# Regrouping VectorE's FFN activation operations inside the step loop of a fused attention and FFN kernel

### What does this kernel compute?

```python
def reference(x, Wq, Wk, Wv, Wo, q_norm_w, k_norm_w, w_gating, w_linear):   # x: 4 x 512 x 256, f32
    xn = _layernorm(x, axis=-1)
    return x + attn(xn) + ffn(xn)

def attn(h):                                # 32 heads, 4 KV heads, head size 128
    q, k, v = h @ Wq, h @ Wk, h @ Wv        # per head
    q, k = rope(rms_norm(q, q_norm_w)), rope(rms_norm(k, k_norm_w))
    p = softmax(where(causal, q @ k.T * HD ** -0.5, min))
    return concat(p @ v) @ Wo

def ffn(h):                                 # hidden size 1024, E4M3 operands, bf16 results
    gate, up = _qdot(h, w_gating[0]), _qdot(h, w_gating[1])
    return _qdot(gelu(gate) * up, w_linear)
```

### What does the change do?

Five of the six operations move. In the step after the gate product, `act_first` parts 0, 1 and 2 now stand together behind `pT_low(t - 1, 1)`; parts 1 and 2 stood one step later, ahead of `masked_min(t, 0)` and of `pT_low(t - 1, 0)`. In the following step `act_second` parts 0 and 1 stand together at the same place; part 0 stood ahead of `masked_min(t, 2)`. `act_second` part 2 stays, and `wf_magic` (weights, early steps) goes behind the group. The operations themselves, the waits and the other engines are the same.

```diff
                 pT_low(t - 2, 3)
-                act_first_at(t - 3, 1)
                 act_second_at(t - 4, 2)
                 masked_min(t, 0)
 ...
                 layernorm(t + 4, 0)
-                act_first_at(t - 3, 2)
                 pT_low(t - 1, 0)
                 layernorm(t + 3, 1)
-                act_second_at(t - 3, 0)
 ...
                 pT_low(t - 1, 1)
-                wf_magic_at(t)
+                act_second_at(t - 3, 0)
                 act_second_at(t - 3, 1)
                 act_first_at(t - 2, 0)
+                act_first_at(t - 2, 1)
+                act_first_at(t - 2, 2)
+                wf_magic_at(t)
                 slot_low(at_step.get(t))
                 pT_low(t - 1, 2)
```

### What did one profiled run look like?

How to read it: one execution, slowest core, us unless ns; L and a number is a source line. 1 busy time by engine, 2 the same in 40 slices (tenths; PEclk the granted TensorE clock), 3 DMA queues, 4 the chain that set the end, 5 groups by cost and what they waited for, 6 DMA issues and landing times.

```text
span 1179.5 us, 27065 instructions
## 1 busy us (share of the span) xinstructions
PE 1137.4 (96%) x7456; PEld 1015.8 (86%) x7456; DVE 1010.4 (86%) x2814; ACT 938.4 (80%) x3398; POOL 739.8 (63%) x938
## 2 busy tenths in 40 slices
PE   5789999999999999999999999999999999999997
PEld 4568888898888899999888899999988888988896
DVE  4899988878999978787899997888689999899983
ACT  5677888878888878977888887887788887788873
POOL 4788877767776645654666664665566665565641
PEclk9899999999999999999999999999999999999999
DMA  3663434544232142443322142253422213222111
GB/s 114 204 219 124 173 120 147 179 126 148 91 106 93 63 153 69 146 138 108 109 73 99 31 140 82 91 156 105 126 72 79 93 63 99 90 64 72 42 39 36
DMA packets 79361, 126.27 MB, mean 107 GB/s; under 512 B 5840, under 2 KB 49872, under 8 KB 74352
## 3 DMA queue, kind: packets, MB, share of 16 engines
q1 hardware_dynamic: 78176, 122.31, 31.8%
q10 hardware_dynamic: 816, 1.57, 0.4%
q0 software_dynamic: 224, 0.66, 0.3%
HBM read 87.82 MB, written 36.70 MB: 106 GB/s over the span
## 4 chain that ended last, share of the span: by engine, by line
PE 82%; DVE 10%; issue 3%; ACT 3%; DMA 1%; POOL 0%; DVEq 0%; SPq 0%; ACTq 0%
PE bank_t L677 10%; PE bank_o L548 6%; PE bank_o L546 6%; PE bank_o L547 6%; PE bank_q L546 5%; PE bank_s L546 5%; PE bank_s L548 5%; PE bank_s L547 5%; PE bank_q L548 5%; PE bank_q L547 5%; PE bank_y L714 5%; PE bank_y L716 4%; PE bank_y L715 4%; PE bank_q L635 4%; PE bank_o L594 2%
## 5 line engine op out<-in xcount | busy, mean ns | idle before, releaser
L1456 POOL TENSOR_SCALAR probs<-probs,inv_sum 128x256 f32<-128x256 f32 (+3 forms) x512 | 285.1, 567 | 224.4 <-DVE inv_sum L889 224.3
L880 DVE CUSTOM_DVE_ANT_0 probs<-bank_s,maskf,q_scale 128x256 f32<-128x256 f32 (+3 forms) x512 | 277.5, 542 | 30.0 <-PE bank_s L659 29.0
L896 DVE TENSOR_TENSOR pT_lo<-bank_t,pT_hi 128x384 fp32r<-128x384 f32 (+2 forms) x512 | 231.6, 453 | 74.8 <-ACT pT_hi L1253 74.6
L1238 ACT ACTIVATE probs<-probs,exp_bias 128x256 f32<-128x256 f32 (+3 forms) x512 | 284.1, 559 | 5.0 <-DVE exp_bias L880 4.1
L1253 ACT ACTIVATE pT_hi<-bank_t 128x384 fp32r<-128x384 f32 (+2 forms) x512 | 208.8, 408 | 56.8 <-PE bank_t L677 56.7
L677 PE MATMUL bank_t<-idf,probs 128*128 128x128 f32 x1280 | 223.3, 273 | 3.6 <-POOL probs L1456 1.8
L1439 POOL TENSOR_TENSOR rope_a<-rope_a,rope_b 128x512 f32<-128x512 f32 x128 | 164.8, 1288 | 52.8 <-DVE rope_b L815 52.4
L1426 POOL TENSOR_TENSOR q_scale<-q_meansq,neg_half 128x4 f32<-128x4 f32 x128 | 131.0, 1023 | 64.8 <-DVE q_meansq L845 63.7
L714 PE MATMUL bank_y<-wo_sb,oT_hi 128*128 128x256 f32 x512 | 158.7, 310 | 4.0 <-DVE oT_lo L903 3.7
L677 PEld LDWEIGHTS bank_t<-idf,probs 128*128 128x128 f32 x1280 | 154.1, 140 | 7.2 <-issue 4.0
L546 PE MATMUL bank_s<-kt_ring,q_hi 128*128 128x256 f32 (+2 forms) x384 | 150.5, 392 | 1.3 <-DVE exp_bias L880 1.2
(11 more groups left out here) (212 smaller groups left out, 2917.2 us busy)
## 6 DMA issues: line engine op xcount, KB each, us to landing
wq_sb<-wq_split SPq DMA_DIRECT2D x24, 1024.0 KB, 5.2
wo_sb<-wo_split SPq DMA_DIRECT2D x96, 256.0 KB, 2.7
wq_split<-wq_sb SPq DMA_DIRECT2D x8, 1024.0 KB, 5.7
wo_split<-wo_sb SPq DMA_DIRECT2D x32, 256.0 KB, 2.2
kt_ring<-kt_split SPq DMA_DIRECT2D x15, 512.0 KB, 3.4
wkv<-wkv_split SPq DMA_DIRECT2D x6, 1024.0 KB, 5.9
v_cur<-v_split SPq DMA_DIRECT2D x15, 384.0 KB, 2.9
wo_raw<-in_wo SPq DMA_DIRECT2D x32, 128.0 KB, 2.5
```

What stands on the lines that cost most here:

```text
L880: dve.tensor_tensor_reduce(probs[:, r, tri(i)], bank_s[i % 2][:, 0:w], maskf[:, S - w:S], scale=q_scale[:, q % 2, i, n % 4:n % 4 + 1], sca ...
L896: dve.tensor_tensor(p_blocks(pT_lo, r, i, w), bank_t[i % 2][:, 0:w * P].rearrange("p (j t) -> p j t", t=P), p_blocks(pT_hi, r, i, w).bitca ...
L1238: act.activation(p, p, ACT.Exp, bias=exp_bias[:, n % 2, i:i + 1], scale=-1.0, accum_out=row_sum[:, n % 2, i:i + 1]).then_inc(exp_done[i], 1)
L1456: pool.tensor_scalar(p, p, inv_sum[:, n % 2, i:i + 1], 1.0, ALU.mult, ALU.mult).then_inc(probs_ready[i], 1)
```

### How long did it take before?

| what | us |
|---|---|
| median of the runs before | 1180.57 |
| profiled execution: its time, its span | 1181.34, 1179.5 |
| TensorE, VectorE, ScalarE, GpSimd busy in the span | 1137.4, 1010.4, 938.4, 739.8 |
| FFN stretch 560 to 690: TensorE, VectorE busy of 130.00 | 129.36, 122.80 |
| stretch without FFN 420 to 540: TensorE, VectorE busy of 120.00 | 120.00, 93.86 |
| chain that ended last, shares | TensorE 82%, VectorE 10%, issue 3%, ScalarE 3% |
| GpSimd's gate product (L1468) at 631.60 in the timeline | 1.17 |
| VectorE's two batch additions (L911) at 639.31 in the chain | 1.28 |

### What was predicted before the run?

TensorE was taken to bound most FFN steps, VectorE only those with batch additions. From 1180.57 us, 2.2 us at most there and about half a microsecond elsewhere, 2.6 in all, gave 1178.0 us, range 1174.5 to 1181.0.

### Did it help?

Change in run time: -0.46%.

The kernel with the regrouped operations takes 1175.04 us (median of 5 runs, 1174.14 to 1176.44) against 1180.57: a ratio of 0.9954 with a 95% interval of 0.9943 to 0.9965, or 5.5 us. The time lies inside the stated range, and the gain is twice the one that was worked out.

What follows compares the result with a forecast made beforehand.

Steps and rivals of the forecast that it cites:

- the three operations become fast: FFN blocks on VectorE: up product, exponent bits and scaling fall from medians to minima, saving 0.45 + 0.21 + 0.86 = 1.52 us per block.
- The 49 us: VectorE's total saving over all blocks if all three operations become fast: 32 x 1.52 us.
- little of VectorE's saved time reaches the end: Whole kernel: of VectorE's 49 us little shortens the run, 2.6 us in all, since TensorE has no room in ordinary steps.
- in ordinary steps TensorE has no room: FFN steps without batch additions: TensorE alone sets the pace at 8.37 us each, so freeing VectorE gains little there.
- about half a microsecond: Gain added for small delays elsewhere, outside the three pairs of steps with batch additions.
- the gain at the batch additions: Three pairs of FFN steps where the chain crosses to VectorE: 0.72 us at most from each.
- The term of 2.2 us: Sum over the three pairs of steps with batch additions, 3 x 0.72 us at most.
- the way to a slower end: Longer group delays third low part, inverse and rotation: 0.22 us in all 32 blocks, about 1187.6 us; chance of slower 0.09.

Runs made afterwards that it cites:

- one half of the change alone: Two runs against the kernel before: only the scaling moved, 1176.88 us; only the product with the up part and the exponent bits moved, 1176.79 us.
- The step of two in memory: Kernel before in its old order, with only the scaling reading and writing its 512 elements even ones first, then odd ones: 1188.26 us, ratio 1.0055.

### Why the direction was right and the size half of it

**The main cause.** The kernel gained 5.5 us (1180.57 to 1175.04), most of it because `q_low`, VectorE's low part of the transposed q, no longer comes late. Before, the scaling, an activation operation on VectorE, met GpSimd's gate product, took 1.13 us instead of 0.28, and held up `q_low` behind it, so that TensorE's next projection of q started 0.35 us late. Twelve ordinary FFN steps, counted from one output projection to the next, took 8.69 to 8.73 us and take 8.37 after: 4.19 us. Two runs show it from both sides. With `q_low` alone moved ahead of the scaling, and every activation operation at its old place, the kernel took 1172.52 us; with VectorE untouched and GpSimd's gate product moved behind the power of q, it took 1173.46 us. In both, these twelve steps took 8.37 us.

**Right: the three operations become fast.** The medians of the product with the up part, the exponent bits and the scaling were forecast to fall to the minima at a place where GpSimd waits. They fell from 868, 488 and 1133 ns to 425, 294 and 283. The 49 us that were worked out from this for VectorE were too many: the three together fell from 71.2 to 33.7 us over the span, 37.5 less. The sum gave the median to all 32 blocks, while the scaling, for one, had a mean of 889 ns, since it was not blocked in every block.

**Right: little of VectorE's saved time reaches the end.** Of these 37.5 us the kernel's time shows 5.5. VectorE's total work was not the limit: with `q_low` alone moved it was busy 1002.6 us and the kernel was faster than after the change, where VectorE was busy 988.5.

**Wrong: "in ordinary steps TensorE has no room".** This step failed. For all delays outside the steps with a batch addition the prediction had about half a microsecond, and the twelve ordinary steps alone gave 4.19. "No room" was read from two steps of 8.37 us each in the second batch, where every second block has no `q_low`. In the third and fourth batch almost every block had one, and the ordinary steps with it took 8.7. TensorE's busy time hid this: from 860 to 980 us it was busy 119.11 of 120, while seven steps there were 2.55 us longer in all than after the change. Three more steps in which a late `q_low` shares the delay with other work gave 1.23, two of them behind batch additions. The last FFN step gave 0.75; there the transposes of the probabilities, which had waited for another low part of VectorE, came 0.8 us sooner. That the stated range, 1174.5 to 1181.0, held the result near its lower end is luck in this respect: most of the gain came from steps in which the prediction saw none.

**Half right: the gain at the batch additions.** 0.72 us was expected from each of three pairs of steps. The pair from which it was read went from 17.47 to 17.35 us: the addition's own 1.28 us on VectorE stayed, and TensorE still waited 0.37 us for it. The two other pairs went from 17.50 and 17.51 us to 17.04 and 17.05. With only the product with the up part and the exponent bits moved they took 17.04 and 17.03, so there the gain came as forecast, from less VectorE work after the addition. The term of 2.2 us measured about 1.0.

**Partly seen: the way to a slower end.** The prediction feared that the longer group of activation operations would hold up what follows it on VectorE: the third low part of the probabilities, the inverse of the row sums and the rotation of q. It counted 0.22 us in all 32 blocks for that; the ordinary steps show none of it. Three steps around 660 to 700 us, which also carry layer norm or batch work, grew by 0.94 us together. In one of them, which went from 8.38 to 8.93 us, VectorE was without a pause from 689.40 to 697.44, and TensorE's first product of that step with the probabilities came 0.24 us later, counted from the step's start, than before:

```profile
693.17 0.43 DVE L970 TENSOR_TENSOR act_b<-act_b,up_b 128x512 bf16<-128x512 bf16 x1
693.63 0.29 DVE L973 TENSOR_SCALAR act_magic<-act_b 128x512 uint16<-128x512 uint16 x1
693.84 0.68 DVE L932 TENSOR_TENSOR xnT_lo<-bank_o,xnT_hi 128x512 fp32r<-128x512 f32 x1
694.44 0.55 DVE L896 TENSOR_TENSOR pT_lo<-bank_t,pT_hi 128x384 fp32r<-128x384 f32 x1
```

In another, which went from 8.87 to 8.97 us, the gate product met the mean square of q instead of the scaling: this operation of 0.16 us took 1.05, and `q_low` stayed late. With the product and the exponent bits alone moved the same three steps grew by 1.12 us; with `q_low` alone moved they shrank by 0.49. Three like steps at the end of the first batch were 0.07 longer after the change and 1.40 shorter with `q_low` moved. The six steps make 2.90 us between the two kernels, of which other steps give back a part: the medians lie 2.52 us apart.

The terms of the profiled executions, whose spans are 1179.5 and 1173.6 us, add up: 4.19 + 1.23 + 0.75 gained, 0.94 + 0.07 given back, is 5.15 before rounding, of 5.13 measured from the 21st output projection on. Another 0.81 lies ahead of it, where the profiles of the kernel before and of the five other variants differ among themselves by up to 1.1 us; no cause is claimed for it.

### What carries over to other kernels?

An operation that is slow at one place and fast at another may be waiting for something: look in the timeline for the other engine's instruction that ends when it ends, and then for what stands behind it in the queue, since that is where the time is lost. Before moving the victim, try moving the one operation that the bottleneck engine waits for, or the other party of the collision; here the first alone gained more than five moved operations (1172.52 us against 1175.04), and the second at least about as much (1173.46, where the intervals of the two ratios overlap). And judge "no room" by more than one stretch: two steps of 8.37 us hid that like steps took 8.7 in another batch.

### What was not expected of the hardware?

- A tiny operation can be caught as well as a large one. The mean square of 128x4 elements takes 0.16 us, and, with one half of the change alone, 1.01 to 1.14 us where it begins 0.15 to 0.18 us behind GpSimd's gate product; beginning 0.05 us ahead of it, as with the whole change, it is not touched. So 0.2 us of order between two engines decides over 1 us.
- The step of two in memory made the scaling slower alone (0.45 instead of 0.28 us) and left it just as much in GpSimd's way (0.86 us more there).
- TensorE's lost 0.35 us hardly shows among its waits, since the modelled end of the last transposes (one row of 0.49 us, behind whose start the projection comes after 0.24 us when `q_low` is not late) covers most of it; the distance between the starts of like matmuls shows it.
